# An attention and expert block on eight cores: shift rows placed by VectorE in one query operand, transposes between columns, the residual as a product

## Chip, cores and metric

The kernel runs on the 8 cores of one Trainium2 chip, one program for all. Each core takes 128 of the 1024 rows for itself and computes keys and values for all 1024. The metric is the device time of the slowest core in microseconds.

## The reference

```python
mod = silu(c) @ wmod                      # six vectors of 256: sa, ca, ga, sb, cb, gb
ga = sign(ga) * max(|ga|, 0.25); gb likewise
h = layernorm(x) * (1 + ca) + sa          # x: 1024 x 256
qkv = h @ Wqkv + bqkv                     # 16 query heads of 16, 4 groups of keys and values
prob = softmax(q k^T / 16); x1 = x + ga * ((prob v) @ Wout + bout)
h = layernorm(x1) * (1 + cb) + sb
scores = softmax over the 2 largest of 8 router logits, 0 elsewhere
out = x1 + gb * sum_e scores[e] * (clipped_glu(h @ Wgu[e] + bgu[e]) @ Wdown[e] + bdown[e])
```

## The kernel before

Each engine has its program written out by hand, and semaphores join them. PSUM has eight banks, each with a fixed use in each part.

**Front.** TensorE opens with filler products (`keep_warm`, L830), then computes four columns of the modulation (`columns`, L824) from `w_mod_a`, with one filler product between two columns and two behind the last. VectorE and ScalarE normalise the rows of x by turns (L573, L409) as GpSimd delivers the reciprocal deviation (L324). Once the columns are done, VectorE copies shift and scale; TensorE transposes four tiles (`transpose_half`, L858), VectorE modulates one half of the features of all four at once (L593) and ScalarE the other (L416), 512 columns each; TensorE projects keys and values (`project_half`, L868). The second four tiles follow. Queries and keys are split into a high and a low part, so that float32r products keep the precision; they are transposed (`key_rows`, `query_rows`) and copied to operands, queries to `q_max`. The columns of the second norm's modulation are computed in two places, the shift ahead of the first head's scores, the scale in the first unit.

**Softmax.** The maximum over the keys of each head and row is found exactly ahead of the exponentials. For each of 16 heads TensorE computes the scores in two halves (`half_scores`, L925) into three banks in turn, and VectorE reduces each half (`half_max`, L667). For the heads of a group, `split_shift` (L699 to L704) turns the maxima into a high and a low part, written into two columns of each head's query rows `qx`. TensorE then transposes the rows of each head once more (`shift_rows`, L944), and ScalarE copies the result to a second operand, `q_exp` (`shifted_queries`, L464). Two rows of ones in the keys add the shift in the product. The exponentials' scores are products of `q_exp` (`unit_scores`, L957), 512 columns at a time; ScalarE takes the exponential (L473), TensorE multiplies by the values (`values`, L973) four tiles of keys at a time. Group 0 comes in two parts of two heads. The table `BETWEEN` says which other steps TensorE takes behind each of the scores: the heads of later groups, the shifts, the gates, the normalisation of finished groups. All shifts, norms and attention transposes share bank 7, in the order of the list `MISC`; each waits for the one before to be read (`misc_free`).

**Beside it.** The experts' first weights are split into high and low parts too: `gu_high_part(i)` copies (i = 0 to 7 on ScalarE, 8 to 15 on VectorE, L689, after the last maxima, in groups of two, three and three, with a norm between them) and GpSimd subtracts (`gu_low_part`, L366), part by part in order, behind which stands the reciprocal deviation of the second norm (L324). The parts of experts 3 to 6 lie in the space of `queries`, behind the steps that no longer need it. GpSimd also makes the two gates, from `gates_raw`.

**Experts.** The projection adds the biased input as a product with the identity (`residual`, L993), and `x1` is copied out (L509). VectorE takes its statistics, GpSimd the deviation, VectorE normalises, TensorE transposes (L1071) with filler before and behind, ScalarE and VectorE modulate, then come router logits (L1079) and eight experts: bias (`gate_up_bias`, L1063), products with high and low parts (L1094 to L1099), activation, transposes (L1108), down products (`down`, L1117) that add up in bank 0. The router's weights times the down biases (L1135) start that sum. At the end VectorE multiplies the sum by the gate (L814) and adds `x1` (L817), and the result is stored.

## Time and profile before

| | |
|---|---|
| median of 3 runs | 92.61 us (92.58 to 94.28) |
| profiled execution, its own time | 92.59 us |
| its span, first to last instruction, slowest core | 90.8 us (89.9 to 90.8 over the cores) |
| TensorE busy | 84.6 us, 93% |
| VectorE busy | 61.1 us, 67% |
| ScalarE busy | 46.9 us, 52% |
| GpSimd busy | 43.1 us, 47% |

The span lies 1.8 us under the time, for what comes before the first and after the last instruction. PE is TensorE, PEld its weight loads, DVE VectorE, ACT ScalarE, POOL GpSimd. A float32 product counts as two passes in the counts of the rows, a transpose or a float32r product as one. Filler counts as busy. The ends of products are modelled, and consecutive operations of an engine overlap a little, so the distance between starts is often shorter than the length of one.

### The profile page before, as it was taken

What the parts mean: (1) busy time and instruction counts of PE and PEld (TensorE: products, weight loads), DVE (VectorE), ACT (ScalarE), POOL (GpSimd) and SP (SyncE); (2) the same over time, 40 slices, a digit from 0 to 9 for tenths busy, and PEclk for the clock granted to TensorE, in tenths of its full rate; (3) what the DMA queues carried; (4) which work ended last, traced back from release to release, by engine and by line L of the source; (5) the groups of instructions that cost most, each with busy time, mean ns of one, the idle gap of its engine ahead of it and who ended that gap; (6) DMA issues with size and microseconds to landing.
All of it is one profiled execution on the core that took longest, in us unless ns stands there. A gap on an engine that the chain in (4) does not pass through costs nothing.

```text
span 90.8 us, 1967 instructions; the slowest of 8 cores (89.9 to 90.8 us)
## 1 busy us (share of the span) xinstructions
PE 84.6 (93%) x701; PEld 70.6 (78%) x701; DVE 61.1 (67%) x167; ACT 46.9 (52%) x108; POOL 43.1 (47%) x46
## 2 busy tenths in 40 slices
PE   5999999999997999999999999999999999999960
PEld 5999999979985987677676658777988777788840
DVE  0560677596898899969978896774584994338030
ACT  5000223564686899988659988511315514446300
POOL 7940321300059988999999899897100000000000
PEclk9999999999999999999999999999999999999999
DMA  1589998998899700798000000000000000000001
GB/s 45 124 60 169 373 284 255 344 374 285 307 350 267 274 11 4 253 321 325 32 0 0 0 7 0 0 4 7 0 0 0 0 0 0 0 4 0 0 7 58
DMA packets 2650, 10.32 MB, mean 114 GB/s; under 512 B 440, under 2 KB 704, under 8 KB 1744
## 3 DMA queue, kind: packets, MB, share of 16 engines
q1 hardware_dynamic: 2640, 10.18, 37.2%
q8 instruction: 6, 0.10, 0.4%
q14 instruction: 4, 0.03, 0.1%
HBM read 10.05 MB, written 0.13 MB: 112 GB/s over the span
## 4 chain that ended last, share of the span: by engine, by line
PE 80%; ACT 8%; DVE 8%; issue 2%; DVEq 0%
PE ps L830 16%; PE ps L973 9%; PE ps L957 8%; PE ps L1117 8%; PE ps L925 5%; PE ps L868 5%; PE ps L1094 4%; PE ps L1095 4%; PE ps L1099 4%; DVE neg_half L667 4%; PE ps L824 3%; ACT probs L473 3%; PE ps L1063 2%; PE ps L1108 2%; PE ps L944 2%; ACT gu_high L487 2%
## 5 line engine op out<-in xcount | busy, mean ns | idle before, releaser
L667 DVE TENSOR_REDUCE neg_half<-ps 128x1 f32<-128x512 f32 x32 | 20.4, 685 | 2.5 <-PE ps L925 2.4
L473 ACT ACTIVATE probs<-ps 128x512 f32<-128x512 f32 (+1 forms) x40 | 18.6, 526 | 2.9 <-PE ps L957 2.5
L830 PE MATMUL ps<-warm 128*128 128x128 f32 x108 | 17.0, 317 | 1.0 <-DVE warm L597 1.0
L830 PEld LDWEIGHTS ps<-warm 128*128 128x128 f32 x108 | 15.9, 230 | 1.1 <-DVE warm L597 1.0
L957 PE MATMUL ps<-queries,keys 128*128 128x512 f32 (+1 forms) x40 | 13.9, 410 | 0.4 <-ACT probs L473 0.4
L925 PE MATMUL ps<-keys,queries 128*128 128x512 f32 x32 | 11.5, 423 | 0.0
L366 POOL TENSOR_TENSOR queries<-early,gu_high 128x512 fp32r<-128x512 f32 x8 | 11.1, 1409 | 0.7 <-DVE gu_high L689 0.7
L957 PEld LDWEIGHTS ps<-queries,keys 128*128 128x128 f32 x40 | 7.3, 190 | 3.7 <-ACT probs L473 1.9
L973 PE MATMUL ps<-probs,v_op 128*32 128x128 f32 x256 | 8.4, 275 | 0.0
L689 DVE CAST gu_high<-early 128x512 fp32r<-128x512 f32 x8 | 8.3, 1086 | 0.0
L324 POOL TENSOR_TENSOR rstd<-var_eps,minus_half 128x2 f32<-128x2 f32 (+1 forms) x5 | 3.7, 735 | 9.4 <-DVE var_eps L569 9.4
L973 PEld LDWEIGHTS ps<-probs,v_op 128*32 128x32 f32 x256 | 6.6, 110 | 1.6 <-issue 0.8
L409 ACT ACTIVATE early<-x_sb,minus_mean,rstd 128x256 f32<-128x256 f32 x4 | 2.4, 600 | 9.1 <-DVE minus_mean L586 9.1
L790 DVE SCALAR_TENSOR_TENSOR probs<-probs,ps 128x256 f32<-128x256 f32 x8 | 3.3, 418 | 5.4 <-ACT probs L530 5.4
L537 ACT COPY probs<-ps 128x256 f32<-128x256 f32 x8 | 3.0, 372 | 7.8 <-PE ps L1108 7.7
L925 PEld LDWEIGHTS ps<-keys,queries 128*128 128x128 f32 x32 | 5.8, 188 | 0.8 <-issue 0.2
L1094 PE MATMUL ps<-gu_high,keys 128*128 128x512 f32 x16 | 6.4, 400 | 0.0
L366 POOL TENSOR_TENSOR gu_low_own<-gu_first,gu_high 128x512 fp32r<-128x512 f32 x4 | 5.1, 1284 | 0.7 <-ACT gu_high L487 0.6
L562 DVE BATCH_NORM_STATS2 stats<-x_sb 128x6 f32<-128x256 f32 x8 | 3.0, 414 | 3.2 <-DMA x_sb<-in_x 3.2
L1099 PE MATMUL ps<-gu_high,keys 128*128 128x512 f32 x16 | 5.0, 394 | 0.0
L334 POOL TENSOR_SCALAR b_gu_raw<-b_gu_raw 40x256 f32<-40x256 f32 x1 | 0.9, 854 | 8.8 <-PE ps L925 8.8
L525 ACT ACTIVATE probs<-ps 128x256 f32<-128x256 f32 x8 | 3.1, 388 | 3.0 <-PE ps L1099 3.0
(141 smaller groups left out, 163.5 us busy)
## 6 DMA issues: line engine op xcount, KB each, us to landing
early<-in_wgu SPq DMA_DIRECT2D x3, 1024.0 KB, 7.1
x_sb<-in_x SPq DMA_DIRECT2D x4, 256.0 KB, 8.3
w_mod_b<-in_wmod_b SPq DMA_DIRECT2D x1, 1024.0 KB, 11.1
gu_first<-in_wgu SPq DMA_DIRECT2D x1, 1024.0 KB, 13.3
w_mod_b<-in_wdown SPq DMA_DIRECT2D x1, 1024.0 KB, 6.5
gu_first<-in_wdown SPq DMA_DIRECT2D x1, 1024.0 KB, 8.0
w_mod_a<-in_wmod_a SPq DMA_DIRECT2D x1, 512.0 KB, 8.7
w_qkv<-in_wqkv SPq DMA_DIRECT2D x1, 384.0 KB, 8.3
```

The source lines that it names most:

```text
L366: nc.gpsimd.tensor_tensor(gu_low[e][:, c, :], w_gu[e // 2][:, e % 2, c, :], gu_high[:, e, c, :].bitcast(F32), ALU.subtract).then_inc(gu_lo, 1)
L473: nc.scalar.activation(probs[:, quad % PROB_BUFS, kt % 4, cols], ps[:, MAX_BANKS + n % SCORE_BANKS, cols], ACT.Exp, scale=1.0 / HD).then_i ...
L667: nc.vector.tensor_reduce(neg_half[:, n, half:half + 1], ps[:, at % MAX_BANKS, :], AXIS_X, ALU.max, negate=True).then_inc(max_done, 1)
L689: nc.vector.tensor_copy(gu_high[:, e, c, :], w_gu[e // 2][:, e % 2, c, :]).then_inc(gu_hi_dve, 1)
L830: nc.tensor.matmul(ps[:, bank, 0:P], warm[:, :], warm[:, :], start=True, stop=True)
L868: last = nc.tensor.matmul(ps[:, 4 + half, at:at + 2 * KV], hT[:, c, t * P:(t + 1) * P], w_qkv[:, c, D:QKV], start=(c == 0), stop=(c == C - 1))
L925: nc.tensor.matmul(ps[:, at % MAX_BANKS, :], q_max[:, g, i, :], k_op[:, g // 2, half * BLK:(half + 1) * BLK], start=True, stop=True).then_ ...
L957: nc.tensor.matmul(ps[:, MAX_BANKS + n % SCORE_BANKS, cols], k_op[:, u // 2, kt * P:(kt + 1) * P], q_exp[:, u, heads, :].rearrange("p i t ...
L973: last = nc.tensor.matmul(ps[i * VW:(i + 1) * VW, 6, 0:P], v_op[:, kt, u, :], probs[:, quad % PROB_BUFS, j, i * P:(i + 1) * P], start=(kt ...
L1094: nc.tensor.matmul(ps[:, bank, :], h2_high[:, c, :], gu_high[:, e, c, :], start=False, stop=False)
L1099: last = nc.tensor.matmul(ps[:, bank, :], h2_low[:, c, :], gu_high[:, e, c, :], start=False, stop=(c == C - 1))
L1117: last = nc.tensor.matmul(ps[:, 0, 0:D], actT[:, e % 2, c, :], w_down(e)[:, c, :], start=False, stop=(e == EXPERTS - 1 and c == IC - 1))
```

## The change

There is one query operand, `q_op`, for maxima and exponentials. `split_shift` writes the high and low shifts into a small tile `shifts`, two columns for each head. `shift_rows` transposes that tile once for a group, to at most eight rows in bank 7. On VectorE `place_shift` multiplies these rows by the mask `own_head` (row r belongs to head r // 2), spread over the heads, and writes eight rows of `q_op`, in the place where the keys now hold eight rows of ones. These rows are zero when the maxima are computed. The places: right behind the first split, behind heads 4, 8 and 12, and behind the last split, ahead of the casts. ScalarE's copies are gone, and half of the space `queries` is free from the start, so GpSimd's subtractions for experts 3 and 4 wait for no maxima.

In the front, the transposes of tiles 0 to 3 stand behind the columns in place of filler; ScalarE copies shift and scale, and modulation goes by pairs of tiles, both halves of the features on ScalarE for tiles 0 to 3, one on each engine for 4 to 7. The columns for the second norm's shift move to those of its scale.

In the experts, VectorE takes the reciprocal of the second gate behind its first two casts, and multiplies `x1` by it behind the norm; TensorE starts the sum in bank 0 with the identity times this product, in place of filler ahead of the logits, and the final addition goes. Two other runs of filler are shorter, one bias product moves among the experts, and the router's transposed weights use bank 7. What is left out below: semaphores and tiles that are only declared, the host's mask, the calls on ScalarE (`modulation_columns`, then both pairs) and the bank of the score transpose.

```diff
+PLACED = {4: (0, 1), 8: (1, 1), 12: (2, 1)}
...
 queries = sb("queries", [P, 2 * G * HPG * P], F32R)
-q_max, q_exp = (queries[:, i * G * HPG * P:(i + 1) * G * HPG * P].rearrange("p (g i t) -> p g i t", g=G, t=P)
-                for i in range(2))
+q_op = queries[:, 0:G * HPG * P].rearrange("p (g i t) -> p g i t", g=G, t=P)
+shifts = sb("shifts", [P, G, HPG, 2], F32R)
...
 size = C * 2 * INNER
-later = [queries[:, i * size:(i + 1) * size] for i in range(EXPERTS - GU_LOW_FIRST - 1)] + [keys[:, T:T + size]]
+later = [queries[:, i * size:(i + 1) * size] for i in (2, 3, 0, 1)] + [keys[:, T:T + size]]
...
     pool.wait_ge(k_ones, 1)
-    nc.gpsimd.memset(kx[:, :, :, 2, 0:2].bitcast(F32), 1.0).then_inc(k_ones, 1)
+    nc.gpsimd.memset(kx[:, :, :, 2, 0:2 * HPG].bitcast(F32), 1.0).then_inc(k_ones, 1)
...
         g = i - GU_LOW_FIRST * C
-        if 0 <= g < G:
-            pool.wait_ge(max_full, HALVES * HPG * (g + 1))
...
-    def modulate(half):
+    def modulation_columns():
+        act.wait_ge(mod_a_full, 1)
+        act.wait_ge(warm_ready, 1)
+        nc.scalar.copy(shift_a[:, :], ps[:, 7, 0:C]).then_inc(mod_a_ready, 1)
+        nc.scalar.activation(scale_a[:, :], ps[:, 7, C:2 * C], ACT.Identity, bias=warm[:, 0:1]).then_inc(mod_a_ready, 1)
+    def modulate(tp, chunks):
...
-        act.wait_ge(xT_full, half + 1)
-        nc.scalar.activation(hT[:, 0, half * BLK:(half + 1) * BLK], ps[:, 2 * half, :], ACT.Identity,
-                             scale=scale_a[:, 0:1], bias=shift_a[:, 0:1]).then_inc(hT_act, 1)
+        act.wait_ge(xT_full, tp // 2 + 1)
+        at = (tp % 2) * 2 * P
+        for c in chunks:
+            nc.scalar.activation(hT[:, c, tp * 2 * P:(tp + 1) * 2 * P], ps[:, 2 * (tp // 2) + c, at:at + 2 * P],
+                                 ACT.Identity, scale=scale_a[:, c:c + 1], bias=shift_a[:, c:c + 1]).then_inc(hT_act, 1)
...
     key_high(0)
-    modulate(1)
+    modulate(2, (0,))
+    modulate(3, (0,))
...
-    def shifted_queries(u, part):
-        heads = heads_of(u, part)
-        act.wait_ge(misc_full, misc_count(("shift", u, part)))
-        nc.scalar.copy(q_exp[:, u, heads, :], ps[:, 7, heads.start * P:heads.stop * P].rearrange(
-            "p (i t) -> p i t", t=P)).then_inc(misc_free, 1)
     def exponentials(u, kt, part):
...
     value_blocks(0)
-    modulate(1)
+    modulate(2)
+    modulate(3)
...
     value_blocks(1)
-    dve.wait_ge(mod_b_full, 1)
-    nc.vector.tensor_copy(shift_b[:, :], ps[:, 2, 0:C]).then_inc(mod_b_ready, 1)
...
         heads = heads_of(u, part)
-        at = rows_of(u) + 2 * HD
-        hi, lo = qx[:, u, heads, at:at + 1], qx[:, u, heads, at + 1:at + 2]
+        hi, lo = shifts[:, u, heads, 0:1], shifts[:, u, heads, 1:2]
...
         dve.wait_ge(max_done, max_step(n.stop - 1, 1) + 1)
-        dve.wait_ge(qx_full, u + 1)
...
+    def place_shift(u, part):
+        heads, at = heads_of(u, part), rows_of(u) + 2 * HD
+        rows, n = 2 * heads.stop, heads.stop - heads.start
+        dve.wait_ge(misc_full, misc_count(("shift", u, part)))
+        nc.vector.tensor_tensor(q_op[at:at + rows, u, heads, :],
+                                ps[0:rows, 7, 0:P].rearrange("p (a t) -> p a t", a=1).to_broadcast([rows, n, P]),
+                                own_head[0:rows, heads].rearrange("p (i a) -> p i a", a=1).to_broadcast(
+                                    [rows, n, P]), ALU.mult).then_inc(misc_free, 1)
...
             split_shift(1, 0, 0)
+            place_shift(0, 0)
+        if n in PLACED:
+            place_shift(*PLACED[n])
...
             dve.wait_ge(misc_full, misc_count(("scale",)))
-            nc.vector.tensor_scalar(scale_b[:, :], ps[:, 7, 0:C], 1.0, None, ALU.add).then_inc(misc_free, 1)
+            nc.vector.tensor_copy(shift_b[:, :], ps[:, 7, 0:C]).then_inc(mod_b_ready, 1)
+            nc.vector.tensor_scalar(scale_b[:, :], ps[:, 7, C:2 * C], 1.0, None, ALU.add).then_inc(misc_free, 1)
...
             normalise_heads(0)
+    place_shift(G - 1, 1)
...
         gu_high_part(i)
+    dve.wait_ge(gates_ready, 1)
+    nc.vector.reciprocal(inverse_gate[:, :], gates[:, 1, :]).then_inc(inverse_ready, 1)
...
     normalise(KT, x1[:, :], x1n[:, :])
+    dve.wait_ge(inverse_ready, 1)
+    nc.vector.tensor_tensor(x1_by_gate[:, :], x1[:, :], inverse_gate[:, :], ALU.mult).then_inc(x1_by_ready, 1)
...
     dve.wait_ge(gates_ready, 1)
-    nc.vector.tensor_tensor(out_sb, ps[:, 0, 0:D], gates[:, 1, :], ALU.mult).then_inc(out_gated, 1)
-    dve.wait_ge(out_gated, 1)
-    dve.wait_ge(x1_ready, 1)
-    nc.vector.tensor_tensor(out_sb, out_sb, x1, ALU.add).then_inc(out_ready, 1)
+    nc.vector.tensor_tensor(out_sb, ps[:, 0, 0:D], gates[:, 1, :], ALU.mult).then_inc(out_ready, 1)
...
+    def transpose_tile(t):
+        if t % 2 == 0:
+            pe.wait_ge(xn_dve, t // 2 + 1)
+        else:
+            pe.wait_ge(xn_act, t // 2 + 1)
+        for c in range(C):
+            at = (t % HALF) * P
+            last = nc.tensor.transpose(ps[:, 2 * (t // HALF) + c, at:at + P], xn[:, t, c * P:(c + 1) * P], ident)
+        return last
...
         last = columns(ps[:, 7, i:i + 1], w_mod_a, i * P)
-        if i < 2 * C - 1:
-            keep_warm(5, 1)
-    last.then_inc(mod_a_full, 1)
-    keep_warm(5, 2)
-    def mod_b_column(bank, i):
+        if i == 2 * C - 1:
+            last.then_inc(mod_a_full, 1)
+        last = transpose_tile(i)
+    last.then_inc(xT_full, 1)
+    def mod_b_column(i):
...
         pe.wait_ge(mod_b_in, 16)
-        return columns(ps[:, bank, i % C:i % C + 1], w_mod_b, D + i * P)
-    def transpose_half(half):
+        return columns(ps[:, 7, i:i + 1], w_mod_b, D + i * P)
+    def project_half(half):
...
         for t in range(half * HALF, (half + 1) * HALF):
-            if t % 2 == 0:
-                pe.wait_ge(xn_dve, t // 2 + 1)
+            if half == 0:
+                pe.wait_ge(hT_act, C * (t // 2 + 1))
...
-                pe.wait_ge(xn_act, t // 2 + 1)
-            for c in range(C):
-                at = (t % HALF) * P
-                last = nc.tensor.transpose(ps[:, 2 * half + c, at:at + P], xn[:, t, c * P:(c + 1) * P], ident)
-        last.then_inc(xT_full, 1)
-    def project_half(half):
-        pe.wait_ge(hT_act, half + 1)
-        pe.wait_ge(hT_dve, half + 1)
-        for t in range(half * HALF, (half + 1) * HALF):
+                pe.wait_ge(hT_act, C * (HALF // 2) + t // 2 - 1)
+                pe.wait_ge(hT_dve, t // 2 - 1)
...
     project_half(0)
-    transpose_half(1)
+    for t in range(HALF, KT):
+        last = transpose_tile(t)
+    last.then_inc(xT_full, 1)
...
-    for c in range(C):
-        last = mod_b_column(2, c)
-    last.then_inc(mod_b_full, 1)
     def half_scores(n, half):
...
             pe.wait_ge(max_done, at - MAX_BANKS + 1)
-        if at == 2:
-            pe.wait_ge(mod_b_ready, 1)
-        nc.tensor.matmul(ps[:, at % MAX_BANKS, :], q_max[:, g, i, :], k_op[:, g // 2, half * BLK:(half + 1) * BLK],
+        nc.tensor.matmul(ps[:, at % MAX_BANKS, :], q_op[:, g, i, :], k_op[:, g // 2, half * BLK:(half + 1) * BLK],
...
         pe.wait_ge(shift_lo, u + 1 + (part if u == 0 else 1))
-        for i in range(HPG)[heads_of(u, part)]:
-            last = nc.tensor.transpose(ps[:, 7, i * P:(i + 1) * P], qx[:, u, i, :].bitcast(F32), ident)
-        last.then_inc(misc_full, 1)
+        to = heads_of(u, part).stop
+        nc.tensor.transpose(ps[0:2 * to, 7, 0:P], shifts[:, u, 0:to, :].rearrange("p i b -> p (i b)").bitcast(F32),
+                            ident).then_inc(misc_full, 1)
...
         nc.tensor.matmul(ps[:, MAX_BANKS + n % SCORE_BANKS, cols], k_op[:, u // 2, kt * P:(kt + 1) * P],
-                         q_exp[:, u, heads, :].rearrange("p i t -> p (i t)"), start=True, stop=True).then_inc(score_full, 1)
+                         q_op[:, u, heads, :].rearrange("p i t -> p (i t)"), start=True, stop=True).then_inc(score_full, 1)
...
+        pe.wait_ge(mod_b_in, 16)
...
     head_rows(G - 1)
-    keep_warm(2, 4)
+    keep_warm(2, 1)
...
         gate_up_bias(e)
-    keep_warm(2, 5)
+    keep_warm(2, 4)
...
     pe.wait_ge(x1_ready, 1)
-    keep_warm(0, 5)
+    keep_warm(0, 1)
+    pe.wait_ge(x1_by_ready, 1)
+    nc.tensor.matmul(ps[:, 0, 0:D], ident, x1_by_gate[:, :], start=True, stop=False)
...
     last.then_inc(logit_full, 1)
-    gate_up_bias(GU_AHEAD - 1)
...
     def gate_up(e):
         bank = GU_BANKS[e % len(GU_BANKS)]
-        if e >= GU_AHEAD:
+        if e >= GU_AHEAD - 1:
```

## Rows read from the trace of the kernel before

**Rows 1.** The page: its head, engine totals, granted clock by slice.
```profile
span 90.8 us, 1967 instructions; the slowest of 8 cores (89.9 to 90.8 us)
PE 84.6 (93%) x701; PEld 70.6 (78%) x701; DVE 61.1 (67%) x167; ACT 46.9 (52%) x108; POOL 43.1 (47%) x46
...
PEclk9999999999999999999999999999999999999999
```

**Rows 2.** Chain that ended last, front: start us, us, engine, line, passes.
```profile
13.54 0.55 PE ps L830 x4
14.09 0.89 PE ps L858 x8
...
16.04 2.04 PE ps L868 x16
...
20.01 2.05 PE ps L868 x16
...
23.37 0.79 PE ps L824 x8
...
24.54 3.40 DVE neg_half L667 x5
```

**Rows 3.** Groups by line: busy us, mean ns of one, idle before, releaser.
```profile
L667 DVE TENSOR_REDUCE neg_half<-ps 128x1 f32<-128x512 f32 x32 | 20.4, 685 | 2.5 <-PE ps L925 2.4
...
L409 ACT ACTIVATE early<-x_sb,minus_mean,rstd 128x256 f32<-128x256 f32 x4 | 2.4, 600 | 9.1 <-DVE minus_mean L586 9.1
...
L624 DVE TENSOR_TENSOR k_f<-ps,rows_all 128x256 f32<-128x256 f32 x2 | 0.8, 424 | 1.1 <-PE ps L868 1.1
...
L676 DVE RECIPROCAL rden<-ps 128x4 f32<-128x4 f32 x4 | 0.7, 178 | 1.0 <-PE ps L981 1.0
...
L776 DVE RECIPROCAL kept_sum<-kept_sum 128x1 f32<-128x1 f32 x1 | 0.2, 164 | 0.0
```

**Rows 4.** Waits: engine and line, waited for: us, times, longest.
```profile
DVE neg_half L667 <- PE ps L925: 2.4, 6, 0.7
```

**Rows 5.** Chain that ended last, into the experts and the end.
```profile
64.76 1.12 PE ps L830 x10
65.88 0.35 PE ps L1079 x4
66.22 0.34 PE ps L1063
...
88.24 0.43 DVE attn_raw L817
```

**Rows 6.** Timeline of the maxima: start us, us, engine, line, operation.
```profile
28.52 0.41 PE L944 MATMUL ps<-first_sb,qx 128*128 128x128 f32 x2 [0.65 <-DVE qx L704]
...
40.12 2.48 DVE L667 TENSOR_REDUCE neg_half<-ps 128x1 f32<-128x512 f32 x4 [0.74 <-PE ps L925]
...
44.12 0.58 ACT L464 CAST queries<-ps 128x512 fp32r<-128x512 f32 x1 [0.53 <-PE ps L944]
...
44.75 0.33 PE L981 MATMUL ps<-first_sb,attn_raw 128*128 128x128 f32 x1 [0.20 <-ACT queries L464]
```

**Rows 7.** Timeline of VectorE and GpSimd, last split to first norm of experts.
```profile
48.30 2.59 POOL L366 TENSOR_TENSOR queries<-early,gu_high 128x512 fp32r<-128x512 f32 x2
...
49.63 1.55 DVE L689 CAST gu_high<-early 128x512 fp32r<-128x512 f32 x1
...
51.26 7.06 POOL L366 TENSOR_TENSOR queries<-early,gu_high 128x512 fp32r<-128x512 f32 x5 [0.37 <-DVE gu_high L689]
...
56.63 0.18 DVE L676 RECIPROCAL rden<-ps 128x4 f32<-128x4 f32 x1 [0.75 <-PE ps L981]
...
60.06 2.69 POOL L366 TENSOR_TENSOR keys<-early,gu_high 128x512 fp32r<-128x512 f32 x2
...
63.23 0.57 POOL L324 TENSOR_TENSOR rstd<-var_eps,minus_half 128x1 f32<-128x1 f32 x1 [0.47 <-DVE var_eps L569]
64.87 0.41 DVE L741 TENSOR_SCALAR attn_raw<-ps,scale_b,shift_b 128x128 f32<-128x128 f32 x1 [0.62 <-PE ps L1071]
```

More of the change, by code:

```diff
@@ L70 @@
 WARM_UP = 30
[L73 removed]
+FIRST = C + P + EXPERTS + EXPERTS * EXPERTS + HPG
 ROWS = QKV + D + EXPERTS
@@ L500, in _ @@
                         attention_out(u - 1)
-                    for what, *which in unit[kt]:
-                        if what == "shift":
-                            shifted_queries(*which)
             attention_out(G - 1)
```

53 lines of the change are left out of this document (28 added, 25 removed).

## Prediction

> **What bounds the kernel now.** I read the page first, then the chain of waits in order of time, then the groups of instructions, then the timelines of single engines around each edit. The page says that TensorE is busy for 93% of a 90.8 us span, at the full granted clock in every slice [rows 1]. That does not make it the bound everywhere, since part of its work is filler. The chain shows three parts. The front, to 24.54 us, is a relay: columns, filler, transposes, modulation (14.98 to 16.04 us), the projection of each half (from 16.04 and from 20.01 us), the modulation columns of the second norm (0.79 us), then the first five maxima on VectorE [rows 2]. From there to about 62 us two engines run side by side: VectorE has 32 maxima of 685 ns [rows 3] and waits only 2.4 us for their scores [rows 4], and TensorE does scores and value products. Then the expert part is TensorE alone, with filler in it and VectorE at the very end [rows 5]. The profiled execution took 92.59 us, 1.8 us more than its span, and stands at the median of the runs, 92.61; I sum against 92.59. A difference under about 2% can't be told from no change here.
>
> **1. Front: transposes between columns, modulation in pairs of tiles.** After the last column stand four passes of filler (0.55 us) and eight transposes (0.89 us), to 14.98 us [rows 2]. Six transposes now lie where filler stood between the columns, and two (a quarter of 0.89 us) behind the last one: 13.54 + 0.22 = about 13.8 us. ScalarE then makes two tiny operations (taken at 0.2 us each, near the 164 ns of the smallest row in [rows 3]) and modulates 256 columns at a time. Such an operation is 0.60 us alone [rows 3], and I take 0.4 us more for the next. The first pair is ready at 13.6 + 0.45 + 1.0 = 15.05 us, and the projection starts at 15.1 instead of 16.04. Its second pair comes 0.8 us later, inside the 1.02 us that TensorE needs for the first two tiles. Gain 0.95 us. The second half repeats this with both engines, by pairs: it starts at about 18.95 instead of 20.01 us, gain 1.06. Then the 0.79 us of columns leave this place [rows 2]; they come back doubled (16 passes) between the first exponentials' scores. Behind them ScalarE's operand copies become the last wait, so I count 0.3 us of the 0.79. The first maximum starts at 24.54 - 1.06 - 0.3 = 23.2 us: **-1.35**, bounds -0.9 and -1.85.
>
> **2. Maxima: VectorE gets what ScalarE had.** ScalarE loses five copies (0.58 us for a full one), and TensorE three of every four shift transposes [rows 6]. VectorE gets five products from PSUM. Two of them have 256 elements: 0.42 us, as the sum of 256 in [rows 3]. Three have 512: four maxima that read 512 elements take 2.48 us in a row [rows 6], so 0.62 us each, and alone at most 0.69 [rows 3]. That they lie on eight partitions saves nothing in this bound. Two also wait. The first stands right behind its own shift: step and transpose take from the last small reduction to 28.93 us in the row of 28.52 [rows 6], about 0.45 us, with the maxima queued behind it. The second waits about as long, because the 1.58 us of columns put TensorE's head 5 and shift later. Reading the two columns costs 0.25. Sum: 0.42 + 0.45 + 0.42 + 0.45 + 3 x 0.62 + 0.25 = 3.85 us, of which the last place (0.62) comes after the last maximum: 3.2 us among the maxima. Against it stand the 2.4 us of waits for scores [rows 4], such as the 0.74 us at 40.12 [rows 6]; TensorE comes earlier, so I let all but 0.3 go. From first maximum to last split was 24.54 to 49.7 us; now 25.2 + 3.2 - 2.1 = 26.3 us, so it ends at 49.5, 0.2 us earlier than before. **The front's 1.35 us is nearly all spent here.** In between, TensorE's head rows 0 wait for VectorE's third product at about 44.5 us instead of ScalarE's copy (start 44.75 in [rows 6]), and values and scores are queued behind it; this too leaves TensorE 0.25 us ahead, not 1.3. Before, TensorE came to the last shift transposes about 0.7 us after the split, at 50.3 us; now at about 50.05. VectorE stands idle until then, and the last product ends near 51.1 us.
>
> **3. Between last split and first norm: VectorE's casts and GpSimd.** Before, the first cast (`gu_high_part(8)`) started right behind the split at 49.63 us, lasted 1.55 us, as GpSimd's own work up to 50.9 us overlapped it, and let GpSimd start its next eight subtractions at 51.26; a cast alone takes about 0.4. GpSimd then goes on at some 1.41 us each (five in 7.06 us) and ends at 62.75, 0.5 us before its reciprocal deviation at 63.23, which the whole expert part needs [rows 7]. Now this first cast comes behind the product at 51.1 us, ends at 51.5, and GpSimd's eight subtractions (about 11.4 us) end at 62.9 to 63.2. So GpSimd becomes the late one: whatever TensorE gained, the deviation starts near 63.3. The reciprocal of 256 elements is not in this trace. The bound below is the 0.42 us of another operation of 256 elements. From above, four elements take 178 and one 164 ns [rows 3], 4.7 ns for each more, so 164 + 255 x 4.7 = 1.36 us; I take that one, as it rests on the same operation. It stands behind two casts and ahead of norm 1; before, norm 2 had 0.75 us of room [rows 7]. Casts each wait for a running subtraction, so the three next casts end at 56.4 to 57 us where norm 2 wants VectorE at 56.3 (56.63 less the lead of 0.3). Row: 178 ns against 164, a small slope. The Trainium skill, "VectorE: DVE Perf Modes", section "First, the fixed hardware budget", says that the divide is iterated with a repeat count of 8; taken as 8 cycles for an element at its 0.96 GHz that is an estimate of 2.1 us, and the sum would then move by 0.3 us for the worse. End of attention and of GpSimd's queue, the two together: **+0.1 us** against before, bounds -0.85 (TensorE's lead kept, GpSimd at work without a gap from 50.2) and +1.0.
>
> **4. Into the experts.** Before, ten filler passes run from 64.76 to 65.88 us, though both halves of the normalised input are there at about 65.3; logits follow, then a bias product, and the first expert's product starts at 66.56 [rows 5]. Now: two filler passes (0.22), the residual product of two passes (0.43, as 256 columns took), which ends at 65.41; logits from 65.45, 0.35 us; first expert at 65.85. That is 0.7 us, of which the bias product (0.23 in its steady place) comes back among the experts: **-0.48**. The new product on VectorE (0.42 us) lies in its wait of 0.62 us ahead of 64.87 [rows 5], and costs 0.42 if that cover is gone. Fewer filler passes ahead of the second head rows are worth 0.04. The score transpose in another bank and the later wait cost nothing: the copy is made about 2 us before it is needed.
>
> **5. End.** The last addition, 0.43 us from 88.24 [rows 5], leaves the chain with its handover: **-0.45**, certain.
>
> Sum: +0.1 - 0.48 - 0.04 - 0.45 = -0.87, so 92.59 - 0.9 = 91.7 us, forecast **91.8**, as the second and third steps have more ways to be late than early.
>
> **Rivals.**
> (a) *VectorE has room, the front's gain lives.* The 2.4 us of waits take the products in. For it: the waits exist and ScalarE and TensorE are relieved. Against: only 2.4 us for 3.2 us, and the products are late where the waits are not. 92.59 - 1.35 - 0.97 = 90.3 us if GpSimd follows; its queue holds it to 92.59 - 0.85 - 0.97 = 90.8.
> (b) *Slower: reciprocal and casts block the norms.* If the reciprocal, an operation from SBUF, also waits for a running subtraction, as the cast of 1.55 us did [rows 7], VectorE loses 1.4 + 1.36 us ahead of norm 1, norm 2 comes about 2 us late, and TensorE's attention transpose and the last value products are queued behind it. GpSimd is held too. It decides the sign from 0.97 us of delay on. 92.59 + 1.9 - 0.97 = 93.5 us; with products at their dear bound and no wait won back, 94.4.
> (c) *A change of partition drains VectorE.* Maxima overlap by 0.685 - 0.62 = 0.065 us [rows 3, 6]. If a product, written to partitions 32 or 96, starts only when the one before has ended, and so does its successor, five products lose 0.13 us each, and their fills count whole: 0.4 to 0.7 us on VectorE ahead of GpSimd's start, so 92.3 us. The Trainium skill, "VectorE: DVE Perf Modes", section "Two Vector instructions with no wait between them", has such a rule: an instruction whose output starts in another group of 32 partitions than the last is held until all earlier ones finish. No row of before has such an output, so the trace cannot decide.
> (d) *The clock falls where filler went.* Full in every slice now [rows 1]; TensorE already waits here and there without a drop. Only a small chance, within (b)'s price.
>
> **How the numbers follow.** Forecast 0.50; (a) 0.15; (b) 0.13, and 0.02 for (d); (c) 0.20. The forecast's own range is 91.3 to 92.3. Range for eight in ten: 90.7 (the better end of (a)) to 93.3 (nearly (b)). More than 2% faster means under 90.76, which takes nearly all of (a): 0.13. More than 2% slower, over 94.46, is only the tail of (b): 0.04. The rest, 0.83, is within 2%.
>
> **What would show it.** The first maximum at 23.2 us, projections at 15.1 and 18.95. VectorE's waits for scores near 0.3 us instead of 2.4, new waits for shift transposes of 0.4 to 1.1 us, last split at 49.5. GpSimd's last subtraction near 63, with little wait ahead of the deviation. The reciprocal's own length. The gap from residual to first expert 0.7 us shorter, and one operation behind the last product. I am wrong if the split comes at 48.5 (then (a)), if norm 2 waits for VectorE by over 1 us (then (b)), or if products are much dearer than 0.69 us.

## The result: 94.62 us, 2.1% slower than before

| | before | after |
|---|---|---|
| device time, median of 4 runs | 93.23 us (92.58 to 94.28) | 94.62 us (94.16 to 95.6) |
| ratio to before | | 1.021, 95% interval 1.018 to 1.024 |
| time and span of the profiled execution | 92.59, 90.8 us | 94.74, 93.0 us |
| first column to first maximum, median core | 13.60 us | 12.05 us |
| first maximum to last split | 25.17 us | 27.15 us |
| last split to norm 2's statistics | 12.58 us | 12.98 us |
| statistics to first expert product | 4.09 us | 3.53 us |
| first expert product to VectorE's last | 22.28 us | 22.14 us |

The forecast of 91.8 us and its range (up to 93.3) both missed. The sign was wrong. The medians are of all runs; the ratios, here and below, leave out runs more than 1.5% above the fastest of their kernel or with one die over 1% longer than the other at a lower clock. How much of the 2.1% belongs to the change, and how much to the runs that happened to be met, only the experiments below tell. The first thing to read is not a stage but the cores, because the slowest one sets the time. The spans and clocks of the kernel after:

```profile
core 0: 90.5 us, clock 1.000
core 1: 90.7 us, clock 0.997
...
core 5: 93.0 us, clock 0.963
...
core 7: 90.4 us, clock 1.000
```

Seven cores end at 90.1 to 90.7 us, much like before (89.9 to 90.8 in [rows 1]). Core 5 ends 2.3 us later. With 1.8 us around the span, the seven would have given 92.5 us and the eighth gives 94.7. The page of core 5 (span, TensorE and VectorE totals, granted clock in 40 slices) answers to [rows 1]:

```profile
span 93.0 us, 1901 instructions; the slowest of 8 cores (90.1 to 93.0 us)
...
PE 84.6 (91%) x666; PEld 68.1 (73%) x666; DVE 63.2 (68%) x171; ACT 46.7 (50%) x109; POOL 43.2 (46%) x46
...
PEclk9999999999998557999999999999999999999999
```

TensorE's busy time is the same 84.6 us with 35 instructions fewer, since a few of them ran at half speed. The windows of core 5 (stretch, its length, busy time and count of each engine, granted clock, DMA share, GB/s) place this:

```profile
26.00:29.00 3.00, 2.44 (x17) 2.15 (x17) 2.51 (x8) 1.70 (x5) 2.78 (x4) 1.00 0.98 325
29.00:30.00 1.00, 1.00 (x8) 1.00 (x8) 0.61 (x5) 0.30 (x2) 1.00 (x2) 0.65 0.72 303
30.00:33.00 3.00, 3.00 (x10) 2.62 (x11) 1.51 (x4) 0.87 (x3) 0.99 (x1) 0.50 0.09 38
33.00:36.00 3.00, 3.00 (x10) 2.44 (x9) 1.79 (x4) 1.93 (x6) 1.27 (x1) 0.50 0.03 5
```

From 30 to 36 us the granted clock is 0.50, the 1.2 GHz level, and TensorE is busy all the time but finishes 20 matmuls in 6 us. VectorE starves beside it, and the stage from first maximum to last split takes 29.5 us on this core. What TensorE did before it fell, from its timeline (start, us, what, idle before and its releaser):

```profile
22.08 0.47 PE L937 MATMUL ps<-keys,queries 128*128 128x512 f32 x1 [0.43 <-ACT queries L450]
...
26.57 0.27 PE L956 MATMUL ps<-first_sb,shifts 128*4 128x128 f32 x1 [0.65 <-DVE shifts L705]
```

It waited 0.43 us for ScalarE's query copies and 0.65 us for the first shift. The second wait is also in the kernel before (0.65 us, [rows 6]). The first is new: there the eight passes of modulation columns stood at this place (0.79 us in [rows 2]) and covered it. The cores that kept the full clock had the same two waits.

The cores at full clock show what the change does apart from this. Core 0's timeline of VectorE answers to [rows 6] and [rows 7]:

```profile
26.90 0.42 DVE L712 TENSOR_TENSOR queries<-ps,first_sb 4x256 fp32r<-4x256 f32 x1 [0.45 <-PE ps L956]
27.34 1.89 DVE L670 TENSOR_REDUCE neg_half<-ps 128x1 f32<-128x512 f32 x3
...
29.52 0.16 DVE L705 TENSOR_REDUCE shifts<-max_parts 128x2 f32<-128x4 f32 x1
29.93 0.16 DVE L732 COPY shift_b<-ps 128x2 f32<-128x2 f32 x1 [0.25 <-PE ps L841]
...
30.39 1.29 DVE L670 TENSOR_REDUCE neg_half<-ps 128x1 f32<-128x512 f32 x2 [0.23 <-PE ps L937]
31.96 0.41 DVE L712 TENSOR_TENSOR queries<-ps,first_sb 8x256 fp32r<-8x256 f32 x1 [0.29 <-PE ps L956]
...
37.77 0.68 DVE L712 TENSOR_TENSOR queries<-ps,first_sb 8x512 fp32r<-8x512 f32 x1
38.49 3.68 DVE L670 TENSOR_REDUCE neg_half<-ps 128x1 f32<-128x512 f32 x6
...
50.49 0.68 DVE L712 TENSOR_TENSOR queries<-ps,first_sb 8x512 fp32r<-8x512 f32 x1 [0.76 <-PE ps L956]
51.20 0.76 DVE L692 CAST gu_high<-early 128x512 fp32r<-128x512 f32 x2
51.88 1.75 DVE L740 RECIPROCAL inverse_gate<-gates 128x256 f32<-128x256 f32 x1
```

Products of 256 elements take 0.41 to 0.42 us, those of 512 take 0.68. The first two and the last wait for their transposes. VectorE also stops for the doubled columns, at 29.93 us. Its waits on core 0 answer to [rows 4] (the 1.0 us for scores include 0.34 ahead of the first maximum):

```profile
DVE neg_half L670 <- PE ps L937: 1.0, 3, 0.4
DVE queries L712 <- PE ps L956: 0.7, 2, 0.5
DVE shift_b L732 <- PE ps L841: 0.2, 1, 0.2
```

And its busy time in that stage (third pair of numbers after the length), first the kernel before, then after:

```profile
24.54:49.71 25.17, 24.12 (x237) 18.80 (x236) 22.63 (x56) 20.65 (x47) 22.49 (x21) 1.00 0.51 168
```

```profile
22.55:49.73 27.18, 25.17 (x237) 18.72 (x236) 25.03 (x60) 19.36 (x43) 23.29 (x21) 1.00 0.52 162
```

VectorE is busy 2.40 us longer and idle 0.39 us less (2.15 instead of 2.54). Its last split ends at the same 49.7 us as before, although it began 2.0 us earlier. GpSimd then stands idle longer, as the first cast comes at 51.20 instead of 49.63 us:

```profile
51.71 2.70 POOL L371 TENSOR_TENSOR queries<-early,gu_high 128x512 fp32r<-128x512 f32 x2 [1.62 <-DVE gu_high L692]
...
63.64 0.57 POOL L331 TENSOR_TENSOR rstd<-var_eps,minus_half 128x1 f32<-128x1 f32 x1 [0.47 <-DVE var_eps L576]
```

### The profile page after: what moved, and what is told of

Its sections match the earlier page's. It is cut to its first block, busy times and chain, and to the rows that moved or that the text cites. A ratio compares the mean times of both kernels' runs of the same rounds, so it can differ in the third digit from the quotient of the medians.

```text
span 93.0 us, 1901 instructions; the slowest of 8 cores (90.1 to 93.0 us)
## 1 busy us (share of the span) xinstructions
PE 84.6 (91%) x666; PEld 68.1 (73%) x666; DVE 63.2 (68%) x171; ACT 46.7 (50%) x109; POOL 43.2 (46%) x46
## 4 chain that ended last, share of the span: by engine, by line
PE 62%; DVE 18%; DMA 9%; ACT 4%; issue 3%; SPq 1%
DMA w_mod_a<-in_wmod_a 9%; PE ps L1133 7%; PE ps L937 7%; PE ps L969 7%; DVE gu_high L692 6%; DVE neg_half L670 5%; PE ps L886 4%; PE ps L985 4%; PE ps L1108 4%; PE ps L1113 4%; PE ps L841 4%; PE ps L1109 4%; PE ps L1024 3%; PE ps L1124 2%; PE ps L1076 2%
## 5 line engine op out<-in xcount | busy, mean ns | idle before, releaser
L969 PE MATMUL ps<-queries,keys 128*128 128x512 f32 (+1 forms) x40 | 15.1, 440 | 0.5 <-ACT probs L484 0.4
L937 PE MATMUL ps<-keys,queries 128*128 128x512 f32 x32 | 13.2, 472 | 0.5 <-ACT queries L450 0.4
L847 PE MATMUL ps<-warm 128*128 128x128 f32 x82 | 12.3, 312 | 1.0 <-DVE warm L605 1.0
L847 PEld LDWEIGHTS ps<-warm 128*128 128x128 f32 x82 | 11.8, 227 | 1.1 <-DVE warm L605 1.0
L969 PEld LDWEIGHTS ps<-queries,keys 128*128 128x128 f32 x40 | 8.2, 215 | 4.3 <-ACT probs L484 2.5
L937 PEld LDWEIGHTS ps<-keys,queries 128*128 128x128 f32 x32 | 6.5, 214 | 2.8 <-issue 1.3
L692 DVE CAST gu_high<-early 128x512 fp32r<-128x512 f32 x8 | 6.7, 886 | 0.0
L712 DVE TENSOR_TENSOR queries<-ps,first_sb 8x512 fp32r<-8x512 f32 (+2 forms) x5 | 2.9, 575 | 3.0 <-PE ps L956 2.9
```

What stands on the lines that cost most here:

```text
L692: nc.vector.tensor_copy(gu_high[:, e, c, :], w_gu[e // 2][:, e % 2, c, :]).then_inc(gu_hi_dve, 1)
L847: nc.tensor.matmul(ps[:, bank, 0:P], warm[:, :], warm[:, :], start=True, stop=True)
L937: nc.tensor.matmul(ps[:, at % MAX_BANKS, :], q_op[:, g, i, :], k_op[:, g // 2, half * BLK:(half + 1) * BLK], start=True, stop=True).then_i ...
L969: nc.tensor.matmul(ps[:, MAX_BANKS + n % SCORE_BANKS, cols], k_op[:, u // 2, kt * P:(kt + 1) * P], q_op[:, u, heads, :].rearrange("p i t - ...
```

## Experiments

Two theories stood against each other, and both can hold in part. Theory A: on some cores TensorE falls to half clock behind waits of its own in the front, and the slowest such core sets the time. Theory B, the rival: VectorE's extra work makes every core slower. In what follows a *full core* is one whose mean granted clock is at least 0.994, and a *fallen core* one below 0.99. The mean span of full cores is the measure of the work itself. Its uncertainty is 1.96 standard errors over runs (too narrow for e14, which has two). A wait at the end (after 88 us) also lowers the clock there in every kernel, but costs nothing.

| kernel | full cores, us | fallen cores | time, median us |
|---|---|---|---|
| before, 83 runs on five chips | 90.1 to 90.4 | 109 of 664 | 92.3 to 93.2 when no core fell |
| after, e1 and e13 | 90.61 ± 0.10, 90.77 ± 0.11 | 80 of 192 | 95.00, 95.76 |
| e2 filler in waits | 90.75 ± 0.23 | 15 of 48 | 96.49 |
| e5 longer start | 91.13 ± 0.18 | 9 of 32 | 96.92 |
| e6 both | 91.29 ± 0.15 | 4 of 48, in one run | 93.6 |
| e10, e18 before, longer start | 90.92 ± 0.12, 91.16 ± 0.07 | 0 of 56 | 93.52, 93.68 |
| e3 no product | 91.24 ± 0.11 | 32 of 96 | 96.46 |
| e4 no placing | 89.25 ± 0.26 | 6 of 48 | 93.27 |
| e7 columns back | 90.15 ± 0.12 | 3 of 32 | 93.97 |
| e8 no placing, columns back | 88.45 ± 0.16 | 8 of 32 | 93.69 |
| e14 rows at partition 0 | 90.33 ± 0.17 | 5 of 16 | 95.68 |
| e11, e16: e8 with longer start | 88.87 ± 0.10, 89.22 ± 0.10 | 3 of 112 | 92.03, 92.80 |
| e12, e15: e11 with filler | 89.39 ± 0.24, 89.52 ± 0.16 | 1 of 64 | 91.77, 91.91 |

What the time adds to the widest span is not the same everywhere either: its median is 1.8 to 1.9 us in most rows, and 2.2 to 2.7 in e2, e4, e5, e8, e11 and e16. No trace shows what it is. The work is therefore judged by the spans of full cores, and a shorter span need not reach the time: e8's full cores are 1.8 us shorter than those of before on the same chip, its median only 0.7 us (93.69 against 94.4).

Chips differ: in the kernel before, 24% of the cores fell on one chip (44 of 184) and 8% on another (18 of 232). So times are compared only between kernels that ran on the same chip in the same set.

### The two kernels again

The kernel after:

> The changed kernel, unaltered. In its profile seven cores kept the span of before (90.1 to 90.7 us) and one, at half the clock from 29 to 36 us, set the time with 93.0. Theory A (the clock falls by chance on one or two of eight cores, after TensorE's waits at 21.5 and 25.9 us): in nearly every run at least one core is below 0.99, on changing cores; time 94.2 to 94.7 us; cores at full clock 90.0 to 90.9 us. Rival B (the change itself costs 2% on every core, by VectorE's added work): all cores slower than those of before by 1.5 us or more in runs without a drop.

> The kernel after, unchanged, beside the versions below on one chip. Theory A (the cost of the change is mostly falls of the clock at its own waits): full-clock cores 90.4 to 90.6, 0.2 above the kernel before; 25 to 45% of the cores fall, time 94.2 to 95. Rival (the falls belong to the chip and not to the kernel): it falls as often as the kernel before on this chip, and the time is within 0.5% of it.

The kernel before:

> The kernel before, unchanged, for its profile and for more runs of it. Theory A (TensorE falls to half clock on some cores after a wait of its own in the front, and the slowest such core sets the time): full-clock cores show a mean span of 90.3 us; the profile, where it has a fallen core, shows the fall at 12 to 15 us, behind the wait for the modulation weights, or behind the wait for the first maxima (27.8 to 28.5 us), and nowhere else before 88 us. Rival (falls come at random places): falls spread over the attention and the experts. Time 92.6 without a fall, 94 to 95 with one.

> The kernel before, unchanged, for a profile of it that holds a fall. Theory A: falls on some cores, all at 12 to 15 us behind the wait for the modulation weights, none at 28 to 31 us behind the wait for the first shift; full-clock cores 90.2 to 90.4. Rival: some of its falls are behind the first shift too, or anywhere in the attention.

All 28 runs of the kernel after, the first four included, had at least one fallen core (90 of 224 cores). Of the 83 runs of before, 61 had one. Since before falls too, the ratio depends on the runs met: 1.021 in the first comparison, 0.997 (0.987 to 1.008) for e1 and 1.003 (0.998 to 1.009) for e13, whose medians are 0.4 and 1.3 us above those of before (and above the times that were expected, 94.7 and 95 at most). At full clock the difference is plain and small: 90.61 against 90.32 ± 0.09 and 90.77 against 90.35 ± 0.08, so 0.3 to 0.4 us. The falls are more frequent in the kernel after on the same chip and in the same set: 44 of 96 cores against 44 of 184 beside e1, and 36 of 96 against 24 of 104 beside e13. So they don't belong to the chip alone. Core 0 of e13 shows both places of the falls in one execution (40 slices of 2.4 us):

```profile
PEclk9999965599999958999999999999999999999999
```

The first lies from 12 to 19 us, the second at 33 to 36 us. The profiles of e9 and e17 caught no fall before 88 us, so where the falls of the kernel before sit was not seen directly.

### Where the falls come from: e2, e5, e6, e10, e18

The edits, e6 being both together (WARM_UP is 34 in e11, e12 and their repeats):

```diff
-WARM_UP = 30
+WARM_UP = 36
...
+            keep_warm(6, 2)
             half_scores(0, 0)
...
+            keep_warm(7, 3)
             shift_rows(0, 0)
```

> The changed kernel with two filler products ahead of the first head's scores and three ahead of the first shift transpose, both in TensorE's waits, nothing else. Theory A: the clock stays full on all cores in most runs, no core over 91 us, time 92.3 to 92.7 us, 2% under the changed kernel. Rival C (the clock falls for another reason, such as the higher load of all engines together or the filler missing among the columns): drops as in the changed kernel, time 94.2 to 94.7 us. If the filler delays the first shift, every core is 0.1 to 0.3 us longer.

> The changed kernel with 36 instead of 30 filler products at the start, so that TensorE works until the first modulation weights have landed on every core (9.4 to 11.3 us so far). In a profile two cores fell to half clock at 13.6 us after a wait there of 0.5 us, and others at 29 us. Theory A (each drop follows a wait; two places): drops at 13 us go, those at 29 us stay; share of cores under 0.99 between 20 and 40% against 46% of the changed kernel. Rival C (drops have nothing to do with waits): share unchanged, 46%. Cores at full clock about 1 us longer than 90.6, since the columns start near 11.5 us.

> As the last, with the five filler products in the waits at 21.5 and 25.9 us too. Theory A: next to no drops, under 10% of cores, time 93.3 to 93.8 us with hardly any scatter. Rival C: 30 to 46% of cores under 0.99 and a time of 95 to 97 us.

e2 missed what was expected of it: 15 of 48 cores still fell, and its median of 96.49 us lies above that of e1. It removed the second place from its profile but not the first. On its core 7 the clock fell behind a wait for the modulation weights:

```profile
11.06 0.58 PE L841 MATMUL ps<-silu_rep,w_mod_a 128*128 128x1 f32 x4 [0.52 <-DMA w_mod_a<-in_wmod_a]
...
12.99 0.63 PE L841 MATMUL ps<-silu_rep,w_mod_a 128*128 128x1 f32 x4
...
13.95 1.92 PE L847 MATMUL ps<-warm 128*128 128x128 f32 x8
```

Eight filler passes take 1.92 us there and 1.05 us at full clock on core 0 of the kernel after. e5 removed the first place and kept the second; its page's clock row falls in the slices from 30.6 us:

```profile
PEclk9999999999999555999999999999999999999999
```

Each edit alone left 28 to 31% of the cores fallen. e6, with both, had one run of 102 us with four fallen cores and five without any fall, 93.5 to 93.85 us. e5 ran on the same chip with a median of 96.92. Of the 3.3 us between them 2.5 lie in the widest span (94.2 to 95.1 us in e5, 91.6 to 92.0 in e6's five), taken off by filler that makes the work itself no shorter (91.29 against 91.13). The other 0.8 is time beyond the span, 2.6 us in e5 and 1.9 in e6, and is not explained. Theory A holds, and theory B can't explain a kernel that does more work in less time.

The 20 profiles of all kernels, 160 cores, say more than any one of them. At the start, 66 cores waited 0.16 us or more for the modulation weights. Eight of these fell at the first place, behind waits of 0.35 to 2.24 us, and none of the 94 others did. Seven kernels (after, e1, e3, e4, e5, e13, e14) have both the wait of 0.43 us and that of 0.65: nine of their 56 cores fell at the second place. The other 13 have only the second wait, or neither because of filler, and none of their 104 cores fell there. No core fell anywhere else before 88 us. So no fall was seen without its waits, but the waits don't suffice: 58 cores waited for the weights, up to 1.72 us, and kept the clock. What decides between the cores stays open.

> The kernel before with 36 columns of start-up matmuls, so that TensorE is still at them when the weights arrive. Theory A: the falls at 12 to 15 us go; if the wait ahead of the first split causes falls also in the kernel before, they stay on some cores at about 30 us and the time is 94 to 96; if it does not, next to no fall is left and the time is 93.1 to 93.6, with full-clock cores at 90.9 to 91.3 (the longer start costs 0.5 to 0.8, as it did on the kernel after). Rival: falls do not follow the waits, and some 20% of the cores still show one.

> The kernel before with the longer start, again, since the first time it ran on a chip where the kernel before rarely fell. Theory A: no fall on any core, full-clock cores 90.8 to 91.1, time 93.3 to 93.7, below the kernel before beside it if that one falls often. Rival: as many falls as the kernel before beside it.

With the longer start the kernel before had no fallen core in 56 (16% without it over all chips; 8 and 13% on these two), though it keeps the 0.65 us wait for the first shift. So that wait alone was harmless there, and before's falls go away with the wait at the start. The longer start costs 0.7 to 1.0 us of span. Against the median of all runs of before on the same chip it lost 0.5 us on the first (93.52 against 93.0) and gained 0.5 us on the second (93.68 against 94.19).

### What the work itself costs: e3, e4, e7, e8, e14

e3 takes the product and the reciprocal out and puts the addition back at the end:

```diff
-            nc.vector.reciprocal(inverse_gate[:, :], gates[:, 1, :]).then_inc(inverse_ready, 1)
...
-            keep_warm(0, 1)
-            nc.tensor.matmul(ps[:, 0, 0:D], ident, x1_by_gate[:, :], start=True, stop=False)
+            keep_warm(0, 3)
```

> The changed kernel without reciprocal and product on VectorE: filler of the same length on TensorE instead, the final addition back. Reciprocal measured 1.66 us of the chain. Theory D (VectorE and GpSimd's queue of casts and subtractions bound this part; GpSimd loses only the 0.36 us in which it waits for the cast behind the reciprocal): cores at full clock 0.35 us earlier at the last norm, 0.43 us later at the end, so 90.6 us, the same as the changed kernel within 0.2. Rival E (the reciprocal ate the front's gain): cores at full clock 89.3 us. The clock drops as in the changed kernel in both.

Without it full cores take 91.24 instead of 90.61 us, 0.63 us more, and neither theory had that. In the profiles only the last stage differs: 22.60 us from the first expert product to VectorE's last, instead of 22.13. That is the addition. From last split to statistics it takes 13.0 us with the reciprocal and without it, so the 1.75 us of the reciprocal cost nothing. The shorter filler ahead of the logits is still in e3, which says nothing of it.

e4 returns to the second operand of the exponentials: four shift transposes, ScalarE's copies, no product of shift rows. e7 puts the moved columns back, e8 does both.

```diff
-                    place_shift(0, 0)
-                if n in PLACED:
-                    place_shift(*PLACED[n])
...
-            place_shift(G - 1, 1)
...
+            shifted_queries(0, 0)
```

```diff
+            for c in range(C):
+                last = mod_b_column(2, c)
+            last.then_inc(mod_b_full, 1)
...
-                for i in range(2 * C):
-                    last = mod_b_column(i)
+                for c in range(C):
+                    last = mod_b_column(7, C + c)
```

> The changed kernel with the shift rows as before: four transposes for a group, ScalarE's copy to a second operand, nothing placed by VectorE; front and product of the residual as changed. Theory D: VectorE loses 3.2 us among the maxima, the last split comes at 48 us instead of 49.7, casts start there, GpSimd's queue runs on without the 1.6 us of waiting; cores at full clock 89.2 to 89.6 us. Rival F (the scores on TensorE bound the maxima, so placing costs nothing): last split still at 49.3 or later, 90.3 us. Clock: TensorE's waits at 21.5 and 25.9 us stay, so drops stay as in the changed kernel (theory A); time 93 to 94 us.

> The changed kernel, with only the second norm's shift columns back in their old place ahead of the first scores (eight passes there, eight in the first unit, as before). In the kernel without placing, the time from first maximum to last split was 26.06 us against 25.17 before, though VectorE had nothing added. Theory G (the moved columns cost 0.9 us among the maxima and gave 0.3 to 0.5 at the front): first maximum 0.3 to 0.5 us later, maxima 0.9 us shorter (26.2 us), cores at full clock 90.1 to 90.2 us. Rival H (those 0.9 us come from the earlier start, TensorE and VectorE out of step): maxima stay at 27.1 us and cores at full clock are 0.4 us longer, 91.0.

> Front and residual product as changed, shift rows and shift columns as before. Theory G: first maximum to last split 25.2 us as before, cores at full clock 88.7 to 88.9 us, 1.5 us under those of before. Rival H: 26.1 us, 89.6.

First maximum to last split takes 26.07 us in e4, 26.36 in e7 and 25.19 in e8, against 27.15 in the kernel after and 25.17 before. So the placing costs 1.1 us and the moved columns 0.8 us, and together they are the whole lengthening of the stage. For e4 the whole span gives 1.36 us: the last placing product no longer delays the casts, and 0.3 us are saved from last split to statistics. e7's columns cost the front 0.45 us again, so moving them loses 0.35 to 0.45 us in all. Where they cost among the maxima, core 0 of e7 shows beside the lines of 29.52 to 30.39 us above:

```profile
30.02 0.16 DVE L708 TENSOR_REDUCE shifts<-max_parts 128x2 f32<-128x4 f32 x1
...
30.16 1.28 DVE L673 TENSOR_REDUCE neg_half<-ps 128x1 f32<-128x512 f32 x2
```

From the split's last step to the next maximum it is 0.14 us here and 0.87 there, nearly the whole 0.8 at one place: VectorE waits for the last of 16 passes, reads two results instead of one, and then waits for scores that stood behind them.

With the columns back there is no wait ahead of the first scores. e8's three falls were at the first place, and e7's profile caught none at all. e4 kept both waits, and its falls were expected to stay as frequent as in e1 (44 of 96 cores), but only 6 of 48 cores fell and none in its profile. So whether the placing has a part in the second falls is open.

e14 leaves the shift rows zero, and writes the products to a tile at partition 0:

```diff
-                nc.vector.tensor_tensor(q_op[at:at + rows, u, heads, :],
+                nc.vector.tensor_tensor(rows_apart[0:rows, heads, :],
```

> The kernel after, but the five placing products write to a tile of their own that starts at partition 0, with the same waits; the shift rows of the operand stay zero, so the exponentials are taken without their shift and the output is not the reference's. Only the partition of the output differs. Theory H (an output in another group of partitions drains VectorE, rival c of the prediction): the five products and their successors give back 0.5 to 0.7 us, and from first maximum to last split it takes 26.5 instead of 27.15 us. Theory L (the price is the products' own length and their waits for the transposes): the stage stays at 27.0 to 27.2 us.

The stage took 26.84 us on its full cores, 0.3 less, between the two theories. The timeline of core 6 shows where:

```profile
27.19 0.41 DVE L713 TENSOR_TENSOR rows_apart<-ps,first_sb 4x256 fp32r<-4x256 f32 x1 [0.46 <-PE ps L957]
27.53 1.86 DVE L671 TENSOR_REDUCE neg_half<-ps 128x1 f32<-128x512 f32 x3
```

From the product's start to the next maximum's it is 0.34 us here and 0.44 us above (26.90 to 27.34): there the maximum starts 0.02 us behind the product's end, here 0.07 us ahead of it. The same 0.1 us shows at each of the five places. So a change of the output's partitions costs some 0.1 us each time, and the last wait for scores takes 0.1 us of it back (0.52 us instead of 0.42). The Trainium skill, "VectorE: DVE Perf Modes", section "Two Vector instructions with no wait between them", says that an instruction whose output starts in another quadrant than the last output is held until the earlier ones finish; this trace agrees, and puts 0.10 us on it.

### Versions that beat both kernels: e11, e16, e12, e15

e8 with a start longer by 4 columns (e11, e16), and the same with e2's two runs of filler (e12, e15). Only the second of them has a wait to fill: ahead of the first scores there is none once the columns are back, and the first filler lengthens the front.

> The change without the placing of shift rows and without the moved columns (so the small transpose for the front is gone again, the product of x1 and gate stays), and with 34 columns of start-up matmuls. Additivity: full-clock cores 88.45 plus 0.3 to 0.7, so 88.8 to 89.2. Theory A: fewer falls at 12 to 15 us than the 8 of 32 cores without the longer start; a wait for the first maxima stays, so some falls at about 29 us are left: time 91.3 in runs without a fall, 93 to 94 in the others. Rival: falls as often as before, median 93.7.

> The same without the filler. Theory A, strict: the wait for the first maxima is still there, so on a chip where the kernel after falls at 29 us this version falls there on 5 to 20% of the cores and its median is 92.5 to 93.5, above the version with filler. Rival: the longer start was all that was needed; no falls, 91.8 to 92.2.

> The same version with filler matmuls in TensorE's two waits ahead of the first scores and ahead of the first shift rows. Theory A: next to no fall on any core, full-clock cores at 88.9 to 89.4, time 91.3 to 91.8 in nearly every run, ratio to the kernel before 0.97 to 0.985. Rival (falls are chance and not the waits'): 15 to 25% of the cores still fall and the median is 93.5 to 94.

> No placing, columns moved back, start longer by 4 columns, filler in both waits, again. Theory A: no or next to no falls on any chip (0 of 32 so far); full-clock cores 89.2 to 89.6, time 91.6 to 91.9. Rival (the last chip was merely a calm one): over 10% of the cores fall and the median is above 92.5.

With the filler the time is 91.7 to 92.0 us in seven of eight runs, on a calm chip and on the one where the kernel after took 95.76. The ratios to before are 0.992 (0.989 to 0.995), less than was expected, and 0.977 (0.971 to 0.984), the latter because before falls there in every run. e11 had no fall in ten runs and still took 92.03 us, not 91.3: the 0.7 is time beyond the span. Without the filler three of 112 cores fell, all on the second chip, and its median was 0.9 us worse; on the first chip nothing fell. That the filler version's spans are 0.3 to 0.5 us longer does not show in its time: the version without it takes 2.5 to 2.6 us beyond its widest span, and the one with it 1.9. This difference is not explained.

## Why the prediction was wrong

Two steps failed: a term of part 2, and the price of rival (d).

**Part 1, front: right, and 0.2 us better.** −1.35 was forecast, −1.55 us measured from first column to first maximum (core 0's projections at 14.48 and 18.25 us, its columns starting 0.4 earlier than before).

**Part 2, maxima: the failing term of the sum.** I had the products and reads at 3.2 us ahead of the last split, waits for transposes included, and that was right: 0.42, 0.41 and two of 0.68 are 2.19, the waits for transposes 0.74, the reads with their wait about 0.4, in all 3.3. The wrong sentence is "I let all but 0.3 go" of the 2.4 us of waits for scores. Inside the stage these waits were 2.2 us before (the 2.4 include 0.18 ahead of the first maximum), and 0.65 us was left on core 0: 0.23 behind the columns and 0.42 at the last head. So 1.5 us came back and not 2.1. I had counted the doubled columns as a delay of head 5's shift and a read of 0.25 us. They stand in TensorE's order in the middle of the maxima, as 16 passes, and VectorE stands behind them: 0.73 us more than with the columns back, as e7 shows, the read and the wait for scores included. The changes of the output's partitions, left to rival (c), have the rest, some 0.3 us. The stage took 27.15 instead of 26.3 us. Of the 1.0 us between the stages' forecast sum (−0.88) and what came out (+0.13), this one has 0.85.

**Part 3, casts and GpSimd: right in size, with another last link.** The first cast ended at about 51.6 us (51.5 forecast), GpSimd at 63.17 (62.9 to 63.2), the deviation started at 63.64 (63.3), 0.4 us later than before. But GpSimd had nothing left to subtract by then and waited 0.47 us for VectorE's variance, exactly as before (63.23 in [rows 7]). Late was VectorE: its last three casts end 0.4 us later, the last heads are normalised behind them, and TensorE waits for that. First the kernel before, then core 0 of the kernel after:

```profile
57.71 2.69 DVE L689 CAST gu_high<-early 128x512 fp32r<-128x512 f32 x3
```

```profile
57.50 3.30 DVE L692 CAST gu_high<-early 128x512 fp32r<-128x512 f32 x3
...
61.30 0.30 PE L998 MATMUL ps<-first_sb,attn 128*128 128x128 f32 x1 [1.16 <-DVE attn L681]
```

The reciprocal took 1.75 us, not 1.36, and e3 shows that it delayed nothing. The line through two tiny reciprocals was too flat, though my upper bound for the end held. The estimate of 2.1 us from the Trainium skill, "VectorE: DVE Perf Modes", section "First, the fixed hardware budget", was too high by 0.35; the measurement lies between the two.

**Parts 4 and 5: right in kind, 0.27 us short.** From statistics to the first expert product the gain is 0.56 us, and 0.14 at the end beside the bias product that came back there. The forecast had 0.75 (0.48, 0.04 and the 0.23 of the bias product) and 0.22. The addition alone, by e3, is 0.47 us (0.45 forecast). No run tests the shorter filler by itself.

**Rival (d), the clock: right as a mechanism, and priced wrongly.** It had 0.02, because "TensorE already waits here and there without a drop". That was one profiled execution, and chance decides which execution and core falls. The runs of before held 94.28 us against 92.58, and I took that spread for noise without a cause. The forecast was summed from 92.59 us, a run in which no core fell; only 22 of the 83 runs of before are such. At full clock the change costs 0.3 to 0.4 us. The rest of the 1.4 us between the first medians (93.23 and 94.62) is falls, and luck in which runs were met: with twelve runs of the kernel after, twice, the medians lay 0.4 and 1.3 us apart. In the profiled execution the falls are worth 2.2 us, 92.5 without core 5 and 94.7 with it. I had looked for the fall "where filler went"; it came where *other useful work* (the columns) had covered a wait.

**Rival (c)** is a real mechanism at 0.10 us a place, 0.3 us in the stage, and not the main cost. **Rivals (a) and (b)** did not happen: the split came at 49.7, and norm 2 did not wait for VectorE.

## What to carry to other kernels

A step moved out of a relay takes its cover along: list which wait of the engine it hid at the old place and which queue it stops at the new one, and price both. On several cores the time is a maximum, so an edit that gives each core a chance to fall to half clock costs its price in nearly every run (here 90 of 224 cores, and all 28 runs); look at the clock of every core in every run before arguing from the stages. A little filler in exactly the waits that precede a fall, on top of a start that outlasts the first load, took 2.5 us off the widest span here for 0.2 us of added work (e6 against e5). Where falls are rare, as for the kernel before on its calmest chip, the longer start alone was a loss.

## What was unexpected of the hardware

- A fall to the 1.2 GHz level can cost one core of eight 1.3 to 3.7 us: full cores of before take 90.3 us, fallen ones 92.4 (mean clock 0.98) and 94.0 (0.96); those of the kernel after 90.7, 92.0 and 93.0. Which core falls changes from run to run, and how often differs by chip.
- Waits of 0.43 and 0.65 us, 4.5 us apart, came before a fall on nine of 56 cores and not on the others, with the same waits; with the second wait alone none of 72 cores fell there.
- On 4 or 8 partitions a VectorE product takes as long as on 128 (0.42 us for 256 elements, as in [rows 3]).
- A reciprocal of 256 elements takes 1.75 us, four times the 0.42 us of a product of that size.
